# The two parts of an expert's first product in two PSUM banks, with GELU on one part while TensorE makes the other

## The edit

A hidden part f now lies in bank 4 + f, for even and odd experts side by side in each bank. GELU of the first part waits for a new semaphore that counts first parts, and GELU of the second part for the whole product. TensorE waits, before it writes part f of expert e, until GELU has read part f of expert e - 1, which lies in the same bank.

```diff
-            hidden_p = [bank[4][:, 0:D], bank[5][:, 0:D]]
+            hidden_p = [[bank[4 + f][:, odd * P:(odd + 1) * P] for f in range(HALF)] for odd in range(2)]
...
+            s_half = sem("hidden_first_half")
...
             def pe_hidden(pe, t, e):
 
                 for f in range(HALF):
+                    wait_for(pe, s_gelu, t.k * (EXPERTS * HALF) + (e * HALF + f - 1))
                     for k in range(HALF):
-                        last = nc.tensor.matmul(hidden_p[e % 2][:, f * P:(f + 1) * P],
-                                                store.moe_w1_sb[:, e, k, f * P:(f + 1) * P],
+                        last = nc.tensor.matmul(hidden_p[e % 2][f], store.moe_w1_sb[:, e, k, f * P:(f + 1) * P],
                                                 y_t[:, k * P:(k + 1) * P], start=(k == 0), stop=(k == 1))
-                last.then_inc(s_hid, 1)
+                    last.then_inc(s_half if f == 0 else s_hid, 1)
 
             def act_gelu(act, t, e):
 
-                act.wait_ge(s_hid, t.k * EXPERTS + e + 2)
                 act.wait_ge(s_exp_y, t.k * EXPERTS + e + 1)
                 for k in range(HALF):
-                    nc.scalar.activation(hidden[e % 2][:, k * P:(k + 1) * P],
-                                         hidden_p[e % 2][:, k * P:(k + 1) * P], ACT.Gelu,
+                    if k == 0:
+                        act.wait_ge(s_half, t.k * EXPERTS + e + 1)
+                    else:
+                        act.wait_ge(s_hid, t.k * EXPERTS + e + 2)
+                    nc.scalar.activation(hidden[e % 2][:, k * P:(k + 1) * P], hidden_p[e % 2][k], ACT.Gelu,
                                          bias=moe_b1_sb[:, e * HALF + k:e * HALF + k + 1]).then_inc(s_gelu, 1)
```

## The computation

```python
x = x + gnn(layernorm(x), edges)          # two graph layers
tokens = layernorm(x)
probs = softmax(tokens @ router_w.T)
rw, re = top_k(probs, 2)                  # combine: the two weights, zero elsewhere
out = tokens
for e in range(8):
    h = gelu(tokens @ w1[e] + b1[e], approximate=False)
    y = h @ w2[e] + b2[e]
    out = out + combine[:, e:e + 1] * y
x = x + out
```

## Where the time went without the edit

| what | value |
|---|---|
| median of 3 runs | 3026.24 us (3025.59 to 3034.2) |
| the profiled execution | 3010.64 us, span 3008.5 us |
| mean granted TensorE clock | 0.964 of full speed |
| TensorE busy | 2659.8 us, 88% of the span |
| ScalarE busy | 994.6 us, 33% |
| VectorE busy | 1330.3 us, 44% |
| GpSimd busy | 2040.4 us, 68% |
| chain that ended last, by engine | TensorE 42%, ScalarE 4%, issue 3%, GpSimd 1% of the span |

### One profiled run, no edit

One profiled execution on the slowest core, in us unless ns is written; L12 is line 12 of the kernel. 1 busy time (PEld: TensorE's weight loads), 2 busy tenths in 40 slices (PEclk: granted clock), 3 DMA queues, 4 the chain that ended last, 5 costly groups with the idle time before them and its releaser, 6 DMA issues.

```text
span 3008.5 us, 61534 instructions
## 1 busy us (share of the span) xinstructions
PE 2659.8 (88%) x22088; PEld 2327.9 (77%) x22088; DVE 1330.3 (44%) x3224; ACT 994.6 (33%) x2061; POOL 2040.4 (68%) x1991
## 2 busy tenths in 40 slices
PE   4859998998988988889769999999999999999998
PEld 3648887887878878888557888888888878787876
DVE  8344544546445364554304343434343434343444
ACT  2522322323233232322103333333333333333344
POOL 3167776777767677777577777676676767676773
PEclk8869999999999999999879999999999999999999
DMA  4134444353535344444675545454545444544442
GB/s 158 61 104 148 145 142 129 104 174 94 188 87 173 102 141 141 135 141 136 205 241 152 157 143 155 133 155 132 153 132 151 134 150 139 149 136 148 136 117 59
DMA packets 192395, 419.86 MB, mean 140 GB/s; under 512 B 62999, under 2 KB 113823, under 8 KB 190195
## 3 DMA queue, kind: packets, MB, share of 16 engines
q0 software_dynamic: 94128, 257.16, 29.1%
q1 hardware_dynamic: 78579, 142.59, 14.2%
q10 hardware_dynamic: 19536, 17.86, 1.8%
HBM read 345.12 MB, written 72.33 MB: 139 GB/s over the span
## 4 chain that ended last, share of the span: by engine, by line
PE 42%; ACT 4%; issue 3%; POOL 1%; DVE 0%; DMA 0%; ACTq 0%; DVEq 0%; POOLq 0%
PE bank L1371 12%; PE bank L2151 12%; PE bank L1352 9%; PE bank L1654 5%; PE bank L1664 2%; ACT L1309 2%; PE bank L1340 1%; ACT hidden L1362 1%; POOL ring L1611 1%; ACT buf_a L1294 1%; ACT small L1309 1%; PE bank L1286 0%; PE bank L1257 0%; PE bank L1331 0%; PE bank L2144 0%
## 5 line engine op out<-in xcount | busy, mean ns | idle before, releaser
L1611 POOL DMA_INDIRECT ring<-table,idx x1936 | 1982.5, 1024 | 786.2 <-issue 580.2
L1855 PE MATMUL bank<-adjacency_tile,rows 128*128 128x128 f32 x4704 | 530.8, 275 | 0.0
L1855 PEld LDWEIGHTS bank<-adjacency_tile,rows 128*128 128x128 f32 x4704 | 528.9, 192 | 0.0
L1371 PE MATMUL bank<-moe_w_sb,hidden 128*128 128x256 f32 x1568 | 416.3, 391 | 57.7 <-ACT hidden L1362 57.7
L1817 PE MATMUL bank<-weights_by_block,source_low_hot 128*128 128x98 f32 x3072 | 400.3, 285 | 62.5 <-ACT adjacency_tile L1831 43.7
L1817 PEld LDWEIGHTS bank<-weights_by_block,source_low_hot 128*128 128x128 f32 x3072 | 379.3, 199 | 97.6 <-ACT adjacency_tile L1831 65.2
L1352 PE MATMUL bank<-buf_a,moe_w_sb 128*128 128x128 f32 x3136 | 412.2, 277 | 0.0
L1352 PEld LDWEIGHTS bank<-buf_a,moe_w_sb 128*128 128x128 f32 x3136 | 392.8, 192 | 10.2
L1362 ACT ACTIVATE hidden<-bank,moe_b_sb 128x128 f32<-128x128 f32 x784 | 240.1, 365 | 403.9 <-PE bank L1352 403.3
L1799 DVE TENSOR_TENSOR source_high_hot<-iota,record_fields 128x392 f32<-128x392 f32 x194 | 109.4, 564 | 576.1 <-PE bank L1817 541.9
L1371 PEld LDWEIGHTS bank<-moe_w_sb,hidden 128*128 128x128 f32 x1568 | 267.0, 190 | 122.4 <-issue 91.0
(11 more groups left out here) (211 smaller groups left out, 1965.2 us busy)
## 6 DMA issues: line engine op xcount, KB each, us to landing
adjacency<-adjacency_tile SPq DMA_DIRECT2D x16, 3136.0 KB, 11.5
adjacency_piece<-adjacency SPq DMA_DIRECT2D x80, 512.0 KB, 4.0
ring<-table,idx POOLq DMA_INDIRECT x1936
adjacency_piece<-adjacency SPq DMA_DIRECT2D x16, 576.0 KB
rows<-in_x SPq DMA_DIRECT2D x7, 896.0 KB, 12.2
table<-rows SPq DMA_DIRECT2D x7, 896.0 KB, 4.1
buf_a<-table SPq DMA_DIRECT2D x49, 128.0 KB
table<-buf_a ACTq DMA_DIRECT2D x49, 128.0 KB
```

Source lines behind the costliest of these rows:

```text
L1371: last = nc.tensor.matmul(expert_p[e % 2], hidden[e % 2][:, f * P:(f + 1) * P], store.moe_w2_sb[:, e, f, :], start=(f == 0), stop=(f == 1))
L1611: nc.gpsimd.indirect_dma_start(ring[:, g.slot * GROUP + c, :], None, table, bass.IndirectOffsetOnAxis(ap=idx[:, layer, g.lane, c:c + 1], a ...
L1855: last = nc.tensor.matmul(apply_p[:, k * P:(k + 1) * P], rows[:, h, k * P:(k + 1) * P], adjacency[:, h, :], start=False, stop=(h == TILES ...
```

## A guess before measuring

It took TensorE to bound the kernel in the second layer. A loss of 0.62 us a tile, 49 x 0.62 = 30 us, with up to 12 us allowed for other waits, gave 3057 us, 8 in 10 between 3042 and 3077.

## On the chip

New time over old: 1.0163, so slower.

With the change the kernel took 3079.66 us (median of 4 runs, 3075.59 to 3089.93) against 3030.22 us before, measured beside it: a ratio of 1.0163, 95% interval 1.0125 to 1.0202. In a second measurement it was 3087.02 us against 3024.72 us, 1.0186 (1.0152 to 1.0221).

The account below looks back on a forecast made before the run.

Parts of the forecast that it names:

- the price of 0.62 us for every tile: Second layer: expert 0's second product begins at 2119.62 instead of 2119.00, no gap takes it up; 49 x 0.62 = 30 us.
- The push: Second layer: expert 1's first product, 0.89 us, moves from inside TensorE's wait to behind it, costing 0.62 us a tile.
- That GELU's start doesn't move: Expert 0 of each tile: softmax exponential and table load hold ScalarE, so GELU still starts at 2118.24.
- an earlier end of GELU removes nothing for experts 2 to 7: Second layer: GELU already runs behind other TensorE work there, so finishing half a microsecond earlier gains nothing.
- The allowance of up to 12 us for the other added waits: The 784 added waits elsewhere are satisfied long before; up to 12 us was allowed for them.
- The rival, that slack elsewhere takes up the delay: Later slack, as in waits for gathered rows, absorbs the delay; time stays near 3026 us; within 0.3% had chance 0.07.

## Afterwards

### Why the prediction was wrong

The prediction said 3057 us, slower, because expert 1's first product no longer fits into TensorE's wait for ScalarE. The direction and this cause were right. But the measured 3079.66 us lies above its range of 3042 to 3077 us: counted from the kernel before, it forecast 31 us of loss, and 49 and 62 us were measured in two comparisons. **The step that failed is the price of 0.62 us for every tile.** It took the products behind the wait at the speed that they had before, and put what a longer wait does to TensorE's clock at nothing. In the runs the granted clock fell behind the wait in 23 of 49 tiles, which cost some 1.5 us more in each.

- **The push: 0.62 us a tile forecast, 0.57 us measured, and the closeness is in part luck.** With both parts of every expert in the same two banks, expert 1's first product must wait for GELU of expert 0, which the exponential and the table load hold back. From the tile's transposes to the edge sum a tile went from 5.35 to 5.92 us where the clock held. That GELU's start doesn't move was right (3.47 us after the transposes before, 3.48 after). Two sizes behind it were off: TensorE started 0.04 us after GELU's first part instead of 0.12, and expert 1's first product took 1.16 us instead of 0.89. So expert 0's second product began 0.82 us later than before instead of 0.62. That it then took 0.87 us instead of 1.13, which the forecast didn't count, made up for it.
- **That one wait is the cause of the loss.** When expert 1 alone got a bank of its own again, without that wait and without the split of its own GELU, the time fell to 0.9983 of the kernel before (0.9952 to 1.0013), with the other experts as in the change. The wait alone, put into the kernel before, cost 95 us.
- **The term left out was the clock.** The prediction counted the longer idle time of TensorE, 1.75 us instead of 1.19, only as time lost. In 23 of 49 tiles the products behind it also ran more slowly, expert 1's first product in 2.08 us instead of 1.16 where a tile was fully caught, as the granted clock fell to 0.55 in that stretch, nearly all of it at 1.2 instead of 2.4 GHz. The kernel before showed 1.00 there. With 12 products of zeros a tile put into the wait, so that TensorE idled 0.44 us instead of 1.75, the clock stayed at 1.00 and the second layer fell from 59.0 us over the kernel before to 20.6. So in the profiled executions 38.4 us of the 59.0 is the clock; 23 tiles at 1.52 us make 35. By the medians it is less sharp: the kernel with the filled wait was 28 us over the kernel before, the change 49 and 62 us, which leaves 21 to 34 us for the clock.
- **That an earlier end of GELU removes nothing for experts 2 to 7 was wrong, by 0.18 us a tile.** The list of waits showed one wait a tile, but between the second products of experts 6 and 7 the weight load came late, which the chain of before shows as 1.92 us for two products of 0.87 us. With the split they took 1.74 us. With expert 1's wait undone the second layer was 7.9 us shorter than before, near 48 x 0.18 = 8.6; in the measured time that gain can't be told from none.
- **The allowance of up to 12 us for the other added waits was not needed.** The kernel that kept the waits of the other seven experts and dropped expert 1's wait for GELU had no loss in the second layer at all. The count of 784 waits "elsewhere" is that of all added waits; 2 x 49 = 98 of them are expert 1's own.
- **The rival, that slack elsewhere takes up the delay, fell.** With the wait alone added to the kernel before, and filled so that the clock held, the second layer was 30.9 us longer, where 48 x 0.57 = 27.4 would be expected of a delay that nothing takes up. With the whole change and the wait filled it was 20.6 us, where 48 x (0.57 - 0.18) = 18.7 would be expected.

The Trainium skill, in "TensorE: Matmul & The Clock Gate", section "HAM oscillation — how this bites in real kernels", describes a loop in which TensorE's wait for a DMA between groups of matmuls puts it back to half rate again in every pass. By that section the trace agrees in kind, behind a wait for ScalarE of 1.75 us and with the products behind it at about half speed, but only in 23 of 49 passes.

What stays open: the wait alone, put into the kernel before, made the clock fall in 33 of 49 tiles (0.95 over 1600 to 2900 us), the whole change in 23 (0.97), at the same 1.75 us of idle time, and it cost 95 us instead of 49 and 62. Which tiles are caught is not chance alone: in both profiled executions of the change it was every third tile from about 2040 to 2960 us and then each of the last five. What sets this was not settled.

### What to carry to other kernels

Work that stands in an engine's wait is free only as long as it may stand there: before a buffer is shared by more users, look at which products run inside a wait today and whether the new sharing puts them behind it. A longer wait of TensorE can cost more than its length, through the clock that the products behind it get; read the granted clock in the stretch behind the wait, and count the tiles, not one tile. And an added overlap is worth what some wait in the profile, one of the weight loads too, loses today, which here was 0.18 us a tile.

### What the runs showed of the hardware

- In the kernel before, a wait of 1.19 us a tile left the granted clock at 1.00 over 1600 to 2900 us; at 1.75 us, with the work of TensorE split around it, it was 0.97 with the change and 0.95 in the kernel with the wait alone; filled to 0.44 us it was 1.00 again in both.
- Products of zeros hold the clock too: 12 of 128 x 256 in float16, 1.47 us a tile, made the second layer of the changed kernel 38 us shorter.
- Behind a wait that let the clock fall, the full speed was back within the tile: granted clock 0.55 from 2130.08 to 2133.63, then 1.00.
- Two GELU instructions back to back took 0.63 us; apart, each started by its own half of the product, 0.75 us. ScalarE's busy time rose from 994.6 to 1036.2 us with the split. No run shows a cost of it: with seven experts split and expert 1 in a bank of its own the second layer was 7.9 us shorter than before.
